# One exponential output weight in a recurrence instead of two, and the sigmoid folded into a scaled logarithm

### What is the reference?

```python
def step(carry, kv):                 # _wkv, over T = 1024, for 8 batches and 512 channels
    aa, bb, pp = carry
    kt, vt = kv
    ww = u + kt
    q = jnp.maximum(pp, ww)
    e1 = jnp.exp(pp - q)
    e2 = jnp.exp(ww - q)
    y = (e1 * aa + e2 * vt) / (e1 * bb + e2)
    ww2 = pp + w
    q2 = jnp.maximum(ww2, kt)
    e1 = jnp.exp(ww2 - q2)
    e2 = jnp.exp(kt - q2)
    return ((e1 * aa + e2 * vt, e1 * bb + e2, q2), y)
...
k = jnp.einsum('btc,dc->btd', xk, Wk)
v = jnp.einsum('btc,dc->btd', xv, Wv)
sr = jax.nn.sigmoid(jnp.einsum('btc,dc->btd', xr, Wr))
rwkv = sr * _wkv(w, time_first, k, v)
return jnp.einsum('btc,dc->btd', rwkv, Wo)
```

### Which lines change?

Before, the output used two weights, ga = exp(-relu(-kp - u)) and gb = exp(-relu(kp + u)), one for the new value and one for the state. Now both are divided by gb: one weight gw = exp(kp + u), capped at 34 ln 2 in its exponent, multiplies v, and the state enters with weight 1. The denominator of the sigmoid was m + ln(1 + exp(-|r|)) in parts, with m added behind the logarithm; now it is 1 + exp(min(-r, 29)) and multiplies the denominator inside a logarithm of scaled argument, whose scale the last exponential takes out by its bias. The order of VectorE's passes is moved a little: the weighted output and the denominator come ahead of the numerator's scan in even units.

```diff
 def evacuate_r(u, old):
     act.wait_ge(in_psum[2], u + 1)
     if old:
-        act.wait_ge(logm_ready, u)
-    nc.scalar.activation(mb, proj[2][:], ACT.Relu, scale=-1.0).then_inc(m_ready, 1)
-    nc.scalar.activation(eb, proj[2][:], ACT.Abs).then_inc(absr_ready, 1)
-    act.wait_ge(absr_ready, u + 1)
-    nc.scalar.activation(eb, eb, ACT.Exp, scale=-1.0).then_inc(eb_ready, 1)
+        act.wait_ge(full_den_ready, u)
+    nc.scalar.activation(er, proj[2][:], ACT.Relu, bias=per["r_floor"][:, 0:1]).then_inc(r_taken, 1)
+    act.wait_ge(r_taken, u + 1)
+    nc.scalar.activation(er, er, ACT.Exp, bias=per["r_floor"][:, 0:1], scale=-1.0).then_inc(er_ready, 1)
...
-def output_weights(u, p, old):
+def output_weight(u, p, old):
     if old:
         act.wait_ge(y_ready, u)
     for i in range(2):
         c = 2 * p + i
-        nc.scalar.activation(ga[:, i], kp[:, i], ACT.Relu, bias=per["neg_u"][:, c:c + 1], scale=-1.0
-                             ).then_inc(ga_arg, 1)
-        nc.scalar.activation(gb[:, i], kp[:, i], ACT.Relu, bias=per["chan"][:, 4, c:c + 1]
-                             ).then_inc(gb_arg, 1)
-    act.wait_ge(ga_arg, u * 2 + 2)
-    nc.scalar.activation(ga[:], ga[:], ACT.Exp, scale=-1.0).then_inc(ga_ready, 1)
-    act.wait_ge(gb_arg, u * 2 + 2)
-    nc.scalar.activation(gb[:], gb[:], ACT.Exp, scale=-1.0).then_inc(gb_ready, 1)
+        nc.scalar.activation(gw[:, i], kp[:, i], ACT.Relu, bias=per["cap_less_u"][:, c:c + 1], scale=-1.0
+                             ).then_inc(gw_arg, 1)
+    act.wait_ge(gw_arg, u * 2 + 2)
+    nc.scalar.activation(gw[:], gw[:], ACT.Exp, bias=per["log_cap"][:, 0:1], scale=-1.0
+                         ).then_inc(gw_ready, 1)
 def log_den(u):
     act.wait_ge(full_den_ready, u + 1)
-    nc.scalar.activation(ga[:], ga[:], ACT.Ln).then_inc(log_ready, 1)
+    nc.scalar.activation(gw[:], gw[:], ACT.Ln, scale=LOG_SCALE).then_inc(log_ready, 1)
 def inverse(u):
-    act.wait_ge(logm_ready, u + 1)
-    nc.scalar.activation(ga[:], ga[:], ACT.Exp, scale=-1.0).then_inc(inv_ready, 1)
+    act.wait_ge(log_ready, u + 1)
+    nc.scalar.activation(gw[:], gw[:], ACT.Exp, bias=per["log_shift"][:, 0:1], scale=-1.0
+                         ).then_inc(inv_ready, 1)
...
-def outputs(u, p, q):
-    st = state[:, p]
+def weighted_output(u, q):
     dve.wait_ge(e2v_ready, u + 1)
-    dve.wait_ge(ga_ready, u + 1)
-    nc.vector.tensor_tensor(vb[:, q], ga[:], vb[:, q], ALU.mult).then_inc(n2_ready, 1)
-    dve.wait_ge(gb_ready, u + 1)
-    dve.wait_ge(num_state, u * 2 + 2)
-    state_part = gb.rearrange("p (o i) t -> p o i t", o=1).to_broadcast([P, 2, 2, ST])
-    nc.vector.tensor_tensor(state_bufs[:], state_part, st[:, 1:3, :, 0:ST], ALU.mult
-                            ).then_inc(state_out, 1)
-def denominator(u):
-    dve.wait_ge(state_out, u + 1)
-    nc.vector.tensor_tensor(ga[:], ga[:], ha[:], ALU.add).then_inc(den_ready, 1)
+    dve.wait_ge(gw_ready, u + 1)
+    nc.vector.tensor_tensor(vb[:, q], gw[:], vb[:, q], ALU.mult).then_inc(n2_ready, 1)
+def denominator(u, p):
+    dve.wait_ge(n2_ready, u + 1)
+    nc.vector.tensor_tensor(gw[:], gw[:], state[:, p, 2, :, 0:ST], ALU.add).then_inc(den_ready, 1)
-def full_denominator(u, q):
-    dve.wait_ge(eb_ready, u + 1)
+def full_denominator(u):
+    dve.wait_ge(er_ready, u + 1)
     dve.wait_ge(den_ready, u + 1)
-    nc.vector.scalar_tensor_tensor(out=ga[:], in0=eb, scalar=1.0, in1=ga[:], op0=ALU.add,
+    nc.vector.scalar_tensor_tensor(out=gw[:], in0=er, scalar=1.0, in1=gw[:], op0=ALU.add,
                                    op1=ALU.mult).then_inc(full_den_ready, 1)
+def numerator(u, p, q):
     dve.wait_ge(n2_ready, u + 1)
-    nc.vector.tensor_tensor(vb[:, q], vb[:, q], e1[:], ALU.add).then_inc(num_ready, 1)
-def log_plus_m(u):
-    dve.wait_ge(log_ready, u + 1)
-    dve.wait_ge(m_ready, u + 1)
-    nc.vector.tensor_tensor(ga[:], ga[:], mb, ALU.add).then_inc(logm_ready, 1)
+    dve.wait_ge(num_state, u * 2 + 2)
+    nc.vector.tensor_tensor(vb[:, q], vb[:, q], state[:, p, 1, :, 0:ST], ALU.add).then_inc(num_ready, 1)
...
 # TensorE, project():
-pe.wait_ge((k_ready, v_ready, absr_ready)[m], u)
+pe.wait_ge((k_ready, v_ready, r_taken)[m], u)
...
 # VectorE, batch():
     weighted_values(u, 0)
     if not last:
         stats(s + 2, h, b * 16 + 32, range(3, TT_), True)
+    weighted_output(u, 0)
+    denominator(u, 0)
     numerator_states(u, 0)
-    outputs(u, 0, 0)
+    full_denominator(u)
     state_start(u + 1, 1, h)
-    denominator(u)
-    full_denominator(u, 0)
-    log_plus_m(u)
+    numerator(u, 0, 0)
     running_max(u + 1, 1)
...
-    outputs(u + 1, 1, 1)
+    weighted_output(u + 1, 1)
     ...
-    denominator(u + 1)
+    denominator(u + 1, 1)
     ...
-    full_denominator(u + 1, 1)
+    full_denominator(u + 1)
     ...
-    log_plus_m(u + 1)
+    numerator(u + 1, 1, 1)
     if ahead:
         running_max(u + 2, 0)
```

More of the change, by code:

```diff
@@ L14 @@
+import math
 from contextlib import ExitStack
@@ L28 @@
 GATE_FLOOR = 0.25
+LOG_CAP = 34 * math.log(2.0)
+R_FLOOR = -29.0
+LOG_SCALE = 1.375 * 2.0 ** -20
 B, T, C = 8, 1024, 512
@@ L78, in attention @@
         r_bufs = sb("r_bufs", [P, 2, 2, ST])
-        mb, eb = r_bufs[:, 0], r_bufs[:, 1]
+        er = r_bufs[:, 0]
         wo_ga = sb("wo_ga", [P, CT, C])
@@ L82, in attention @@
         e1, ha = state_bufs[:, 0], state_bufs[:, 1]
-        out_weights = sb("out_weights", [P, 2, 2, ST])
-        ga, gb = out_weights[:, 0], out_weights[:, 1]
+        gw = sb("out_weight", [P, 2, ST])
         yT = sb("yT", [P, 2, CT, ST])
@@ L165, in attention @@
         v_ready = sem("v_ready")
-        m_ready = sem("m_ready")
-        absr_ready = sem("absr_ready")
-        eb_ready = sem("eb_ready")
+        r_taken = sem("r_taken")
+        er_ready = sem("er_ready")
         init_ready = sem("init_ready")
@@ L173, in attention @@
         ha_arg = sem("ha_arg")
-        ga_arg = sem("ga_arg")
-        gb_arg = sem("gb_arg")
         e1_ready = sem("e1_ready")
         ha_ready = sem("ha_ready")
-        ga_ready = sem("ga_ready")
-        gb_ready = sem("gb_ready")
+        gw_arg = sem("gw_arg")
+        gw_ready = sem("gw_ready")
         den_state = sem("den_state")
@@ L183, in attention @@
         n2_ready = sem("n2_ready")
-        state_out = sem("state_out")
         den_ready = sem("den_ready")
@@ L187, in attention @@
         log_ready = sem("log_ready")
-        logm_ready = sem("logm_ready")
         inv_ready = sem("inv_ready")
@@ L287, in _ @@
             pool.memset(per["eps"][:], EPS).then_inc(eps_ready, 1)
+            pool.memset(per["r_floor"][:], -R_FLOOR).then_inc(eps_ready, 1)
+            pool.memset(per["log_shift"][:], math.log(LOG_SCALE)).then_inc(eps_ready, 1)
+            pool.memset(per["log_cap"][:], LOG_CAP).then_inc(eps_ready, 1)
             pool.wait_ge(ident_zero, 1)
@@ L427, in _ @@
             nc.scalar.activation(per["neg_w"][:], per["chan"][:, 3, :], ACT.Exp).then_inc(decay_ready, 1)
-            act.wait_ge(eps_ready, 1)
+            act.wait_ge(eps_ready, 4)
             transposed_weights(0)
@@ L447, in _ @@
             evacuate_kv(0, 0, 1, False)
-            output_weights(0, 0, False)
+            output_weight(0, 0, False)
             def batch(b, first, last):
@@ L474, in batch @@
                         mixprods(s + 1, 1, range(CT), True)
-                    output_weights(u + 1, 1, True)
+                    output_weight(u + 1, 1, True)
                     if ahead:
@@ L490, in batch @@
                         evacuate_kv(u + 2, 0, 1, True)
-                        output_weights(u + 2, 0, True)
+                        output_weight(u + 2, 0, True)
             over_batches(act, batch)
@@ L775, in denominator @@
-            def denominator(u):
-                dve.wait_ge(state_out, u + 1)
-                nc.vector.tensor_tensor(ga[:], ga[:], ha[:], ALU.add).then_inc(den_ready, 1)
-            def full_denominator(u, q):
-                dve.wait_ge(eb_ready, u + 1)
-                dve.wait_ge(den_ready, u + 1)
-                nc.vector.scalar_tensor_tensor(out=ga[:], in0=eb, scalar=1.0, in1=ga[:], op0=ALU.add,
-                                               op1=ALU.mult).then_inc(full_den_ready, 1)
-                dve.wait_ge(n2_ready, u + 1)
-                nc.vector.tensor_tensor(vb[:, q], vb[:, q], e1[:], ALU.add).then_inc(num_ready, 1)
@@ new lines, in full_denominator @@
+            def full_denominator(u):
+                dve.wait_ge(er_ready, u + 1)
+                dve.wait_ge(den_ready, u + 1)
+                nc.vector.scalar_tensor_tensor(out=gw[:], in0=er, scalar=1.0, in1=gw[:], op0=ALU.add,
+                                               op1=ALU.mult).then_inc(full_den_ready, 1)
+            def numerator(u, p, q):
+                dve.wait_ge(n2_ready, u + 1)
+                dve.wait_ge(num_state, u * 2 + 2)
+                nc.vector.tensor_tensor(vb[:, q], vb[:, q], state[:, p, 1, :, 0:ST], ALU.add).then_inc(num_ready, 1)
@@ L798, in output @@
```

(9 more changed lines are left out.)

### Where does the old version spend its time?

The page is one execution under the profiler, slowest core; times in us unless marked ns, Lnnn a source line. Parts: engine busy times, 40 slices in busy tenths (PEclk is TensorE's granted clock), DMA queues, the critical chain, the costliest instruction groups (busy, mean ns, idle before and its releaser), DMA issues. The chain is left out here.

```text
span 1727.9 us, 17469 instructions
## 1 busy us (share of the span) xinstructions
PE 1606.3 (93%) x6085; PEld 1119.3 (65%) x6085; DVE 1180.7 (68%) x1473; ACT 1001.4 (58%) x1379; POOL 8.0 (0%) x11
## 2 busy tenths in 40 slices
PE   5989999989999999999998769999999999999997
PEld 3645565555555555555555258888888888888886
DVE  4899999999999999999999464323232323232335
ACT  4787888888888888888886274222222222222221
POOL 0000000000000000000000010000000000000000
PEclk9999999999999999999999989999999999999999
DMA  7001211122012101221021230101010101010212
GB/s 268 25 7 49 79 73 31 49 73 79 24 49 79 73 30 49 73 79 49 0 104 49 93 127 25 49 0 50 1 49 0 50 1 49 0 49 0 86 49 98
DMA packets 48279, 93.63 MB, mean 54 GB/s; under 512 B 3893, under 2 KB 3913, under 8 KB 48225
## 3 DMA queue, kind: packets, MB, share of 16 engines
q1 hardware_dynamic: 48224, 92.88, 15.3%
HBM read 71.87 MB, written 21.00 MB: 54 GB/s over the span
## 5 line engine op out<-in xcount | busy, mean ns | idle before, releaser
L1095 ACT ACTIVATE h_raw<-up 128x512 f32<-128x512 f32 x128 | 76.5, 598 | 469.8 <-PE up L1187 469.1
L1256 DVE TENSOR_TENSOR h_lo<-h_raw,h_hi 128x512 fp32r<-128x512 f32 x128 | 88.4, 692 | 242.5 <-ACT h_hi L1100 242.5
L526 PE MATMUL proj<-mix_hi,wT_hi 128*128 128x512 f32 x512 | 217.4, 425 | 37.1 <-DVE mix_lo L717 37.1
L549 PE MATMUL misc<-wo_ga,yT 128*128 128x512 f32 x512 | 230.6, 604 | 19.0 <-DVE wo_ga L806 17.9
L1266 DVE TENSOR_TENSOR y<-down,y 128x512 f32<-128x512 f32 x128 | 88.3, 691 | 211.3 <-PE down L1205 211.3
L531 PE MATMUL proj<-whole,wT 128*128 128x512 f32 x512 | 227.8, 598 | 3.9 <-DVE whole L710 3.9
L527 PE MATMUL proj<-mix_lo,wT_hi 128*128 128x512 f32 x512 | 206.8, 404 | 0.0
L528 PE MATMUL proj<-mix_hi,wT_lo 128*128 128x512 f32 x512 | 206.7, 404 | 0.0
L1185 PE MATMUL up<-xT_hi,w_hi 128*128 128x512 f32 x512 | 200.4, 391 | 5.5 <-issue 3.9
L1203 PE MATMUL down<-w_hi,h_hi 128*128 128x512 f32 x512 | 199.3, 389 | 0.9 <-ACT h_raw L1127 0.9
L1187 PE MATMUL up<-xT_hi,w_lo 128*128 128x512 f32 x512 | 199.8, 390 | 0.0
(11 more groups left out here) (125 smaller groups left out, 2421.8 us busy)
## 6 DMA issues: line engine op xcount, KB each, us to landing
xin<-in_x SPq DMA_DIRECT2D x16, 1024.0 KB, 5.3
xres<-in_x SPq DMA_DIRECT2D x16, 1024.0 KB, 7.3
ffn_wraw<-in_w SPq DMA_DIRECT2D x16, 1024.0 KB, 5.5
out<-xres SPq DMA_DIRECT2D x15, 1024.0 KB, 4.7
x<-out SPq DMA_DIRECT2D x4, 1024.0 KB, 7.8
out<-y SPq DMA_DIRECT2D x16, 256.0 KB, 2.0
y<-out SPq DMA_DIRECT2D x3, 1024.0 KB, 12.1
whole<-in_wmod SPq DMA_DIRECT2D x1, 2048.0 KB, 14.5
```

Of the source, the lines that this page charges most:

```text
L526: nc.tensor.matmul(proj[m][:, i], hi, mix_hi[:, m, c], start=(c == 0), stop=False)
L549: last = nc.tensor.matmul(misc[:, t % 2], yT[:, h, c, t * P:(t + 1) * P], wo_ga[:, c], start=(c == 0), stop=(c == CT - 1))
```

### What were the times without the change?

| | |
|---|---|
| median of 3 runs | 1727.7 us (1726.23 to 1727.92) |
| span of the profiled execution | 1727.9 us |
| TensorE matmul busy | 1606.3 us (93%) |
| VectorE busy | 1180.7 us (68%) |
| ScalarE busy | 1001.4 us (58%) |

### Did it help?

New time over old: 0.9524, so faster.

The changed kernel takes 1646.27 us (median; 1644.33 to 1646.94) against 1727.81 us before: 81.5 us less, a ratio of 0.9524 with a 95% interval of 0.9511 to 0.9538. The profiled execution of the changed kernel spans 1644.0 us, where that of before spans 1727.9.

What follows compares the result with a forecast made beforehand. Relieved of VectorE's queue, TensorE would set the pace: 66 us of its idle time plus up to 18 us of clock make 84 us, four fifths about 67, so 1727.7 - 67 = 1661 us, range 1643 to 1685.

Steps and rivals of the forecast that it cites:

- VectorE's queue held TensorE up: In the recurrence TensorE waits mainly for mix_lo, which VectorE makes in program order: 33.9 us in 700.
- TensorE would then set the pace: In the recurrence VectorE's 196.5 us of 200 fall to 171, below TensorE's 185, so only TensorE's idle time can be won.
- 112 us of VectorE time: The doubled state product and the addition of m leave VectorE: 3.51 us in each of 32 units.
- The share of idle time that would be won: TensorE's idle time in the recurrence, mean 7.4%, about 66 us over 890 us; four fifths counted as won.
- the busy time that TensorE would save: Some recurrence matmuls ran at the lower clock level; a queue without gaps might win back up to 2%, 18 us.
- four fifths of both: Some recurrence waits will stay, so four fifths of 84 us of idle time and clock are taken, about 67 us.
- The granted clock of 0.98: TensorE's clock reading in the recurrence before the change, taken to allow up to 2% more, 18 us.
- ScalarE's saving: ScalarE loses two Relu halves, an Exp and the Abs: some 3.5 us a unit, about 112 us.
- The round trip between logarithm and inverse: In the sigmoid's path, the trip to VectorE between logarithm and inverse goes; no size was given.
- The way to a slower kernel: Output weight's earlier wait and single buffer stall both queues, 1 us net in each of 16 steps: 1744 us; slower, chance 0.03.

### Why was the prediction right, and which term was too small?

The forecast was 1661 us, with a range of 1643 to 1685, and the kernel took 1646.3 us.

**That VectorE's queue held TensorE up was right, and it is the main cause.** With two passes of the removed lengths (2.285 and 1.218 us a unit) put back on VectorE as unused work, and all the rest of the change left in, the kernel took 1734.6 us against 1728.3 before: the whole gain is gone. TensorE's waits for `mix_lo`, the low part of its input that VectorE makes, are 37.7 us in 600 there, as against 29.3 us before and 4.1 us after the change. With those waits nearly gone TensorE does the recurrence in 811 us instead of 894.

**That TensorE would then set the pace, so that 112 us of VectorE time bring less than 112 us, was right.** After the change TensorE is busy for 595.9 of 600 us. One more VectorE pass taken away, 39 us in all, brought only 5.2 us (1641.1 us), and TensorE was then busy for all 600. One pass more cost 20.0 us (1666.2 us), and the next 73 us cost 68.4 (1734.6 us). The step from unit to unit tells the same: 31 units take 884.2 us before and 802.4 after, 57.0 and 51.8 us for two units.

**The share of idle time that would be won was right; the busy time that TensorE would save was sized too small.** The sum took 66 us of TensorE's idle time and at most 18 us from the clock, and then four fifths of both, 67 us. Over the same recurrence work idle time fell from 68.0 to 12.5 us, 55.5 us, where four fifths of 66 are 53. But the same matmuls also took 27.5 us less busy time, where the forecast had about 14. About 19 of the 27.5 are the clock: before, it was at the lower level for 41.0 us of the recurrence, with TensorE busy for 38.1 of them; after, never between 56 and 867 us. Two errors are in that term. The granted clock of 0.98 was read between 400 and 800 us only, while the stretch from 56 to 200 us had 0.95. And it was cut to four fifths, as if some low-clock time had to stay, though here it all came back: the clock was 1.00 in every stretch from 56 to 800 us after. The other 8 us or so of busy time have no term in the sum. Some 3 of them, by an estimate, are the ends of matmuls in front of waits, which count as busy; the rest is not explained. The 13 us missing here are most of the 15 us by which the forecast lay above the time. A wait can cost more than its length: after one of 2.5 us nine matmuls started about 0.4 us apart instead of 0.23, another 1.7 us. Of twelve waits of 2.5 to 2.8 us seven had the lower level with them and five had not.

**ScalarE's saving was mis-sized and its part left unsaid.** It was put at 3.5 us a unit, from a Relu pair, an Exp and an Abs. ScalarE's mean durations before add up to 10.1 us a unit for the output weights, the sigmoid and the two last passes, and to 7.0 us after, so it is 3.1 us: four passes now take their bias from a tile and are about 0.1 us longer, for instance 1153 ns against 1046 for the exponential of the output weight. The Trainium skill, "ScalarE: Activation LUTs", section "What ACT_TABLE_LOAD costs", puts each such 128x1 operand at about 93 ns, and the trace agrees, with 86 to 107 ns. ScalarE's time was not without effect: with 3.5 us of unused passes a unit put back on ScalarE, and VectorE's saving kept, the kernel took 1672.6 us, 26.4 us more. With VectorE's time put back instead, ScalarE's saving was worth nothing. So VectorE's relief opens the gain, and about 55 of the 81.5 us come with it even beside a ScalarE that is busy for 547 of 600 us; the remaining 26 need both. That experiment put back 0.4 us a unit more than the change had removed, so 26 is an upper estimate.

**The round trip between logarithm and inverse counted for little.** With the old sigmoid and its sum of m put back and the single weight kept, the kernel took 1678.2 us. A VectorE pass of the same length outside that path gave 1666.2 us, so 11.9 us are left for the round trip and ScalarE's extra pass together, if the costs add.

**The way to a slower kernel did not come about.** The forecast named stalls from the earlier wait for the output weight and its single buffer, at 1744 us. In the changed trace VectorE's wait for the weight and ScalarE's wait for its free buffer do not appear among the waits between 200 and 850 us.

### What carries over to other kernels?

Where one engine in front is nearly full and the one behind it waits, take the price of the front engine's work only down to the point where the engine behind has no idle time left; that idle time, and not the sum of removed passes, is the gain. Add to it half of TensorE's busy time at the lower clock level, read over the whole stage: here 19 us, and all of it came back when the gaps closed. An engine that is third in the line (here ScalarE, busy for 84% of the stage) can be worth nothing as long as the first is full and up to a third of the gain once it isn't, so the effect of two savings can't be read from either alone.

### What was not expected of the hardware?

- The clock's part was nearly a quarter of the gain, about 19 of 83 us in the recurrence, though no wait before was longer than 4.6 us. Waits of one length differed: of twelve of 2.5 to 2.8 us seven came with the lower level.
- TensorE's price for VectorE's time bends sharply. In steps of 39 us of VectorE time around the changed kernel it is 0.13 us for each us below and 0.51 above, and for the 73 us beyond that 0.93 (5.2 / 39, 20.0 / 39, 68.4 / 73). VectorE was busy for 92, 95 and 97% of 200 to 800 us at the first three points and still for 97% at the last.
